# A four-layer transformer stack on eight cores: four VectorE jobs given away or shortened, weights loaded in short rows, and every engine's order of work rewritten

## The chip, the cores and the metric

The kernel runs on all 8 cores of one Trainium2 chip. Each core has five engines that run their own instruction streams and meet at semaphores: TensorE (PE in the profile, with its weight loads as PEld), VectorE (DVE), ScalarE (ACT), GpSimd (POOL) and SyncE (SP), which here only issues DMAs. The metric is the device time in microseconds (us) of the slowest core.

## What is computed

The input is a batch of 64 sequences of 128 rows with 256 features, and a context of the same shape. Four layers follow one another; the batch is independent, so each core takes 8 sequences.

```python
def reference(x, ctx_1024, mask_Bx1xSxS2_ff0, mask_Bx1xSxS2_fk0, ...):
    x = _L0_xattn_ref(x, ctx_1024, ...)   # self attention (causal), cross attention, MLP; LayerNorm after each
    x = _L1_xattn_ref(x, ctx_1024, ...)   # RMSNorm, rotary, 16 query heads on 4 key heads, gated MLP of width 1024
    x = _L2_xattn_ref(x, ctx_1024, ...)   # LayerNorm, 16 heads, residual
    x = _L3_xattn_ref(x, ctx_1024, ...)   # half-masked, clipped scores, 16 heads, residual, LayerNorm
    return x
```

In `_L0` a score column counts as unused beyond a length that is itself computed, which is why the kernel has a "penalty":

```python
lengths = jnp.sum(energy[:, :, 0, :] != 0, axis=-1)
energy = jnp.where(cols[None, None, None, :] >= lengths[:, :, None, None], -jnp.inf, energy)
```

In `_L3` a score is multiplied by `0.5 * mask + 0.5` before it is clipped to +-50.

## The kernel before

**Steps.** Attention number `a` (0 and 1 in the first layer, 2, 3 and 4 in the other three) of sequence `b` (0 to 7) is cut into named steps, written `name.a.u.b`, where `u` is one of four groups of heads. For each engine a string in `ORDERS` lists its steps in the order in which it runs them; the instruction stream is laid out from it, so an engine whose next step is not ready waits, and all that is behind it waits too. The eight sequences go through in two rounds of four (`G = 4` places in each buffer), and steps of several sequences are interleaved so that TensorE has matmuls of one while another is in its vector work. `BANKS` gives each step its PSUM bank.

**The steps that matter here.** For attentions 0, 1 and 3, `keys` and `queries` make the projections; `first_row` (attentions 0 and 1) makes the scores of the first query; `length_penalty` on VectorE turns them into `pen`, which TensorE adds into the scores at the head of `nat`. `nat` writes scores by query, VectorE takes their row maxima (`soft`, L1180), splits them in three bf16 `parts` (L1191, L1192), TensorE transposes these (`lift`, L684), VectorE copies the result from PSUM to `lifted` (`spread`, L1200), and TensorE adds it to the scores by key (`flip`, L656; `shift`, L692); ScalarE then takes exponentials (L854), `values` multiplies with V, `attended` normalizes, `zT` and `o` project. For attention 0 `causal_blocks` adds the causal masks `before_key` (in `nat`) and `after_query` (in `flip`), which GpSimd makes at the start, four instructions each. `down` ends the gated MLP; its statistics go to GpSimd (`rstd_4`), and `norm_x4` (L1308) writes the normalized rows that `tr.3` transposes. `mask4` (L1312) turns a mask into its factor for attention 4.

**Weights.** They are packed in one row of SBUF per partition. SyncE loads them in ten pieces (`LOADS`), one DMA each, so a DMA has 128 rows of 512 to 4096 floats; the later ones are issued when certain `keys` steps have begun (`keys_made`). TensorE waits in `ready` for 16 on the semaphore of the piece.

At its start TensorE also runs 14 matmuls whose output nobody reads (`stay_busy`, L730).

## Time and profile before

| | |
|---|---|
| median of 3 runs | 516.72 us (513.57, 516.72, 517.91) |
| the profiled execution, as timed | 518.26 us |
| its span on the slowest core (7), first to last instruction | 516.4 us |
| spans of the eight cores | 509.6, 513.5, 511.2, 515.6, 511.5, 515.4, 511.7, 516.4 us |
| busy on core 7: PE, PEld | 492.5 us (95%), 418.1 us (81%) |
| busy on core 7: DVE, ACT, POOL | 308.3 us (60%), 298.0 us (58%), 186.3 us (36%) |

The span is 1.9 us shorter than the execution's own time; that much lies around it. "Granted clock" is the share of full speed that TensorE was given: 1.00 is 2.4 GHz, 0.50 is 1.2 GHz. A wait marked "issue" is one for which the profile shows no releaser. The DMA queue named q1 carries the kernel's transfers, q8 and q14 ("instruction") carry the engines' own instructions.

### The profile page before, as it was taken

The page shows a single profiled execution, that of the slowest core. Times are in us where ns is not written, and L with a number is a line of the kernel's source. Part 1 is how long each engine was busy: PE and PEld are TensorE (multiplying, and loading weights), DVE is VectorE, ACT ScalarE, POOL GpSimd, SP SyncE. Part 2 cuts the span into 40 slices and gives each one's busy share as a digit, 9 for nine tenths or more (in the row PEclk, how much of TensorE's full clock was granted, in tenths as well). Part 3 has the DMA queues.
Part 4 walks back from the last instruction along what each step waited for, and adds up shares of the span by engine and source line. Part 5 has one row for each costly group of instructions (what it writes and reads, how often), then busy time and mean ns, then how long its engine had stood idle before and what let it go on. Part 6 is the DMA issues. An engine that isn't in the chain of part 4 may idle for free.

```text
span 516.4 us, 15306 instructions; the slowest of 8 cores (509.6 to 516.4 us)
## 1 busy us (share of the span) xinstructions
PE 492.5 (95%) x6294; PEld 418.1 (81%) x6294; DVE 308.3 (60%) x1035; ACT 298.0 (58%) x882; POOL 186.3 (36%) x362
## 2 busy tenths in 40 slices
PE   8799698999999999999999999999999999999993
PEld 5678586899798899888887887797989889798872
DVE  0577758896533334545688888876854263443476
ACT  2445255477785524567856755576577348537792
POOL 4212212578933301001512442556654524101072
PEclk9999889999999999999999999999999999999998
DMA  7465535000000100010000000000000000000001
GB/s 191 149 162 148 165 126 204 1 1 13 18 11 1 48 11 11 12 32 22 27 13 23 18 2 13 1 4 1 1 3 2 1 3 0 1 2 3 1 1 42
DMA packets 10309, 19.22 MB, mean 37 GB/s; under 512 B 1024, under 2 KB 8448, under 8 KB 9344
## 3 DMA queue, kind: packets, MB, share of 16 engines
q1 hardware_dynamic: 10240, 18.25, 11.8%
q8 instruction: 50, 0.82, 0.7%
q14 instruction: 19, 0.16, 0.1%
HBM read 17.20 MB, written 1.05 MB: 35 GB/s over the span
## 4 chain that ended last, share of the span: by engine, by line
PE 78%; DVE 12%; issue 3%; ACT 3%; POOL 2%; DMA 1%; SPq 0%; POOLq 0%; DVEq 0%
PE gen_ps L539 46%; PE gen_ps L531 9%; PE scores_ps L656 5%; PE scores_ps L634 5%; PE gen_ps L710 4%; DVE words L1180 4%; PE gen_ps L722 3%; PE scores_ps L630 3%; ACT probT L854 2%; PE scores_ps L692 1%; DMA consts<-consts_dram 1%; PE scores_ps L620 1%; POOL rstd L980 1%; DVE xs L1152 1%; PE scores_ps L648 1%
## 5 line engine op out<-in xcount | busy, mean ns | idle before, releaser
L539 PE MATMUL gen_ps<-actT,w_sb 128*128 128x128 f32 x1344 | 170.3, 279 | 4.9 <-issue 3.1
L539 PEld LDWEIGHTS gen_ps<-actT,w_sb 128*128 128x128 f32 x1344 | 161.3, 194 | 10.3 <-issue 5.7
L980 POOL TENSOR_TENSOR rstd<-ve,consts 128x1 f32<-128x1 f32 x56 | 32.5, 583 | 146.2 <-DVE ve L1142 113.7
L1180 DVE TENSOR_REDUCE words<-scores_ps 128x4 f32<-128x512 f32 x96 | 60.6, 682 | 39.5 <-PE scores_ps L634 39.4
L854 ACT ACTIVATE probT<-scores_ps 128x512 f32<-128x512 f32 x96 | 51.2, 606 | 40.1 <-PE scores_ps L692 40.1
L539 PE MATMUL gen_ps<-w_sb,actT 128*128 128x256 f32 x224 | 59.5, 389 | 1.0 <-ACT actT L917 0.7
L539 PE MATMUL gen_ps<-w_sb,wide 128*128 128x256 f32 x256 | 57.8, 381 | 0.0
L1067 POOL TENSOR_SCALAR prob<-prob,rden 128x128 f32<-128x128 f32 x128 | 45.8, 378 | 27.0 <-DVE rden L1240 27.0
L539 PEld LDWEIGHTS gen_ps<-w_sb,wide 128*128 128x128 f32 x256 | 47.6, 190 | 6.5 <-ACT wide L830 0.3
L861 ACT ACTIVATE prob<-prob,negmax 128x128 f32<-128x128 f32 x128 | 49.6, 395 | 5.5 <-DVE negmax L1170 5.5
L830 ACT ACTIVATE wide<-gen_ps 128x512 f32<-128x512 f32 x48 | 28.4, 598 | 29.9 <-PE gen_ps L710 20.9
L539 PEld LDWEIGHTS gen_ps<-w_sb,actT 128*128 128x128 f32 x224 | 38.9, 193 | 5.7 <-ACT actT L917 1.0
L1026 POOL TENSOR_SCALAR probT<-probT 128x512 f32<-128x512 f32 x32 | 19.6, 627 | 49.3 <-DVE probT L1177 49.3
L656 PE MATMUL scores_ps<-wide,plainT 32*128 32x256 f32 x512 | 35.3, 390 | 0.3 <-ACT wide L879 0.3
L1170 DVE CUSTOM_DVE_ANT_0 prob<-scores_ps,mask 128x128 f32<-128x128 f32 x128 | 28.6, 283 | 10.0 <-PE scores_ps L630 9.0
L710 PE MATMUL gen_ps<-probT,v 128*32 128x128 f32 x1024 | 34.2, 275 | 0.2 <-ACT probT L857 0.2
L710 PEld LDWEIGHTS gen_ps<-probT,v 128*32 128x32 f32 x1024 | 26.1, 109 | 5.7 <-issue 3.0
L634 PE MATMUL scores_ps<-plainT,wide 32*128 32x128 f32 x768 | 27.3, 279 | 0.0
L656 PEld LDWEIGHTS scores_ps<-wide,plainT 32*128 32x128 f32 x512 | 23.4, 184 | 4.5 <-issue 2.2
L879 ACT ACTIVATE wide<-gen_ps,head_bias,consts 128x128 f32<-128x128 f32 x64 | 24.1, 464 | 4.1 <-PE gen_ps L539 4.0
L634 PEld LDWEIGHTS scores_ps<-plainT,wide 32*128 32x128 f32 x768 | 23.6, 187 | 3.1 <-issue 2.8
L1053 POOL TENSOR_TENSOR wide<-wide 128x256 f32<-128x256 f32 x32 | 23.1, 745 | 6.5 <-DVE wide L1214 6.5
(125 smaller groups left out, 800.5 us busy)
## 6 DMA issues: line engine op xcount, KB each, us to landing
w_sb<-weights_dram SPq DMA_DIRECT2D x4, 1024.0 KB, 7.0
w_sb<-weights_dram SPq DMA_DIRECT2D x1, 2048.0 KB, 11.2
w_sb<-weights_dram SPq DMA_DIRECT2D x1, 1536.0 KB, 9.1
w_sb<-weights_dram SPq DMA_DIRECT2D x1, 1280.0 KB, 12.6
out_dram<-res SPq DMA_DIRECT2D x8, 128.0 KB, 1.7
w_sb<-weights_dram SPq DMA_DIRECT2D x3, 256.0 KB, 5.2
actT<-xT_dram SPq DMA_DIRECT2D x5, 128.0 KB, 2.6
rows_sb<-rows_dram SPq DMA_DIRECT2D x1, 640.0 KB, 6.9
```

Source lines behind the costliest of these rows:

```text
L531: last = nc.tensor.transpose(ps[:, k * P:(k + 1) * P], src, ident)
L539: last = nc.tensor.matmul(ps, lhsT(c), rhs(c), start=(c == 0), stop=(c == chunks - 1))
L634: last = nc.tensor.matmul(scores_ps[:, u, at], qT[rows, g, k // PAIR, k % PAIR, :], plainT[rows, g, k // PAIR, :], start=(a == 3), stop=Tr ...
L656: last = nc.tensor.matmul(scores_ps[:, u, c * PAIR * S:(c + 1) * PAIR * S], plainT[rows_of(u), g, c, :], qT[rows_of(u), g, c, :, :].rearra ...
L710: last = nc.tensor.matmul(ps[32 * k:32 * k + 32, u * S:(u + 1) * S], v16[:, b % G, HU * u + k, :], probT[:, slot, u, k, :], start=True, st ...
L830: release(nc.scalar.activation(dst, take(act, name, b)[:, 0:width], ACT.Copy), name, b)
L854: ins = nc.scalar.activation(probT[:, slot, u, :, :], scores_ps[:, u, :], ACT.Exp)
L861: ins = nc.scalar.activation(prob[:, u, k, :], prob[:, u, k, :], ACT.Exp, scale=-1.0, bias=negmax[:, u, k:k + 1], accum_out=den[:, u, k:k ...
L980: nc.gpsimd.tensor_tensor(dst, src, const("expo")[:, 0:width], ALU.pow)\
L1067: ins = nc.gpsimd.tensor_scalar(prob[:, u, k, :], prob[:, u, k, :], rden2[:, u, k:k + 1], 0.0, ALU.mult, ALU.add)
L1170: ins = nc.vector.tensor_tensor_reduce(out=prob[:, u, k, :], in0=ps[:, k, :], in1=mask1[:, g, :], scale=-1.0, scalar=3.4e38, op0=ALU.add, ...
L1180: ins = nc.vector.tensor_reduce(top[:, u, :], ps, AX.X, ALU.max, negate=True)
```

## The change

**VectorE's work.** (1) `spread`, 24 copies of 128x128 from PSUM to bf16, moves to ScalarE. (2) `norm_x4`, 8 norms of 128x256, moves to GpSimd, where it is two instructions: minus the mean into `below`, then add and multiply. (3) `mask4`, 8 small instructions, moves to GpSimd. (4) In `length_penalty` one of the two steps of 128x1 between the count and `pen` goes (16 instructions); the count begins at -1 and two constants change so that one multiply and minimum does for both.

**Weights.** Each of the ten pieces is cut into DMAs of at most 512 floats per partition. Three of the ten had that size; the other seven, of 2560, 3072, 2048, 4096, 2048, 2048 and 2048 floats, become 5, 6, 4, 8, 4, 4 and 4 DMAs.

**Waits.** `nat` of attention 0 waits for the first four of GpSimd's eight mask instructions, no longer for all eight.

**Order.** All strings of `ORDERS` but SyncE's and all of `BANKS` are new.

```diff
@@ -82,195 +82,193 @@
     "PE":
-        "queries.0.0.0 keys.0.0.0 keys.0.0.1 first_row.0.0.0 queries.0.0.1 nat.0.0.0 queries.0.0.2 flip.0.0.0 "
...
+        "queries.0.0.0 keys.0.0.0 first_row.0.0.0 queries.0.0.1 nat.0.0.0 keys.0.0.1 queries.0.0.2 lift.0.0.0 "
...
@@ -280,16 +278,31 @@
+PIECE = 512
+
+
+def pieces(first, last):
+
+    at, end = W_OFF[first][0], sum(W_OFF[last])
+    return [(x, min(x + PIECE, end)) for x in range(at, end, PIECE)]
+
+
+def landed(load):
+
+    name, first, last = next(l for l in LOADS if l[0] == load)
+    return 16 * len(pieces(first, last))
...
@@ -512,7 +526,8 @@
-                once(pe, sem(f"w_{load_of(w)}"), 16)
+                load = load_of(w)
+                once(pe, sem(f"w_{load}"), landed(load))
...
@@ -639,7 +654,7 @@
-                once(pe, sem("causal"), 2 * R)
+                once(pe, sem("causal"), R if mask is before_key else 2 * R)
...
@@ -863,6 +878,13 @@
+            def spread_parts(a, b):
+
+                ps = take(act, f"l{a}", b)
+                if SHIFTED[a, b]:
+                    once(act, sem("shifted"), SHIFTED[a, b])
+                release(nc.scalar.activation(lifted[:, :], ps[:, 0:P], ACT.Copy), f"l{a}", b)
...
@@ -1020,6 +1044,18 @@
+                elif name == "norm_x4":
+                    pool.wait_ge(sem("ve_4"), b + 1)
+                    nc.gpsimd.tensor_scalar(below[:, g:g + 1], mv[:, g, 0:1], -1.0, 0.0, ALU.mult, ALU.add)\
+                        .then_inc(sem("below"), 1)
+                    pool.wait_ge(sem("rstd_4"), b + 1)
+                    pool.wait_ge(sem("below"), b + 1)
+                    nc.gpsimd.tensor_scalar(zn[:, g, :], xs[:, g, :], below[:, g:g + 1], rstd[:, g, 0:1],
+                                            ALU.add, ALU.mult).then_inc(sem("n4"), 1)
+                elif name == "mask4":
+                    pool.wait_ge(*loaded("mask3", b))
+                    nc.gpsimd.tensor_scalar(fT[:, g, :], mask3[:, g, :], 0.5, 0.5, ALU.mult, ALU.add)\
+                        .then_inc(sem("factor4"), 1)
...
@@ -1108,17 +1144,15 @@
-                ins = nc.vector.tensor_scalar(nz[:, :], ps[:, 0:S], const("unused"), 0.0, ALU.not_equal, ALU.add,
+                ins = nc.vector.tensor_scalar(nz[:, :], ps[:, 0:S], const("unused"), -1.0, ALU.not_equal, ALU.add,
                                               accum_out=count[:, g:g + 1])
...
-                link(nc.vector.tensor_scalar(fill[:, g, 0:1], count[:, g:g + 1], 0.5, const("empty"), ALU.is_lt,
-                                             ALU.mult))
-                link(nc.vector.tensor_scalar(fill[:, g, 1:2], fill[:, g, 0:1], 1.0e10, const("base"), ALU.mult,
-                                             ALU.add))
+                link(nc.vector.tensor_scalar(fill[:, g:g + 1], count[:, g:g + 1], const("empty"), const("base"),
+                                             ALU.mult, ALU.min))
                 nc.vector.tensor_scalar(pen[:, g, :], const("iota"), count[:, g:g + 1],
-                                        fill[:, g, 1:2], ALU.is_ge, ALU.mult).then_inc(sem(f"pen_{a}"), 1)
+                                        fill[:, g:g + 1], ALU.is_gt, ALU.mult).then_inc(sem(f"pen_{a}"), 1)
...
@@ -1328,8 +1345,8 @@
                 def fetch(name, first, last):
-                    at, end = W_OFF[first][0], sum(W_OFF[last])
-                    sp.dma_start(w_sb[:, at:end], w_d[:, at:end]).then_inc(sem(f"w_{name}"), 16)
+                    for at, end in pieces(first, last):
+                        sp.dma_start(w_sb[:, at:end], w_d[:, at:end]).then_inc(sem(f"w_{name}"), 16)
```

TensorE's first rows, before. A row is one line's run of instructions, with what it writes and reads and how many; `gen_ps<-actT,w_sb` x4 with the x2 behind it is a `keys` step, x4 alone a `queries` step, `plainT,q0` is `first_row`.

```order
4 L539 MATMUL gen_ps<-actT,w_sb 128x128 x4
5 L539 MATMUL gen_ps<-w_sb,actT 128x256 x2
6 L539 MATMUL gen_ps<-actT,w_sb 128x128 x4
7 L539 MATMUL gen_ps<-w_sb,actT 128x256 x2
8 L539 MATMUL gen_ps<-plainT,q0 128x128 x2
9 L539 MATMUL gen_ps<-actT,w_sb 128x128 x4
10 L620 MATMUL scores_ps<-pen,pick 128x128 x16
11 L648 MATMUL scores_ps<-ident_b,before_key 128x4x32 x16
12 L634 MATMUL scores_ps<-plainT,wide 128x128 x16
13 L539 MATMUL gen_ps<-actT,w_sb 128x128 x4
14 L673 MATMUL scores_ps<-pick,pen 128x512 x4
```

The same place in the changed kernel:

```order
4 L554 MATMUL gen_ps<-actT,w_sb 128x128 x4
5 L554 MATMUL gen_ps<-w_sb,actT 128x256 x2
6 L554 MATMUL gen_ps<-plainT,q0 128x128 x2
7 L554 MATMUL gen_ps<-actT,w_sb 128x128 x4
8 L635 MATMUL scores_ps<-pen,pick 128x128 x16
9 L663 MATMUL scores_ps<-ident_b,before_key 128x4x32 x16
10 L649 MATMUL scores_ps<-plainT,wide 128x128 x16
11 L554 MATMUL gen_ps<-actT,w_sb 128x128 x4
12 L554 MATMUL gen_ps<-w_sb,actT 128x256 x2
13 L554 MATMUL gen_ps<-actT,w_sb 128x128 x4
14 L699 MATMUL gen_ps<-ident_b,words 128x128
15 L688 MATMUL scores_ps<-pick,pen 128x512 x4
```

The `keys` step of sequence 1 moved from ahead of the first `first_row` and `nat` to behind them.

ScalarE's first rows, before: `plainT` and `v16` are the copies of a `keys` step, `wide` those of a `queries` step.

```order
3 L837 ACTIVATE plainT<-gen_ps 128x256
4 L843 ACTIVATE v16<-gen_ps 128x16x16
5 L876 ACTIVATE wide<-gen_ps,consts 128x2x128 x2
6 L837 ACTIVATE plainT<-gen_ps 128x256
7 L843 ACTIVATE v16<-gen_ps 128x16x16
8 L876 ACTIVATE wide<-gen_ps,consts 128x2x128 x4
9 L945 ACTIVATE zn,total<-ctx_rms 128x256 x2
```

The same place in the changed kernel:

```order
3 L898 ACTIVATE wide<-gen_ps,consts 128x2x128 x2
4 L852 ACTIVATE plainT<-gen_ps 128x256
5 L858 ACTIVATE v16<-gen_ps 128x16x16
6 L898 ACTIVATE wide<-gen_ps,consts 128x2x128 x2
7 L969 ACTIVATE zn,total<-ctx_rms 128x256 x2
8 L886 ACTIVATE lifted<-gen_ps 128x128
9 L852 ACTIVATE plainT<-gen_ps 128x256
```

ScalarE now copies the first queries ahead of the first keys, and row 8 is the first `spread`.

TensorE's last rows, before: row 527 is the last `nat` (`nat.4.0.7`), `probT,v16` are `values` steps, `consts,wide` `attended`, `consts,zn` `zT`, `w_sb,actT` `o`.

```order
527 L656 MATMUL scores_ps<-wide,plainT 128x256 x8
528 L531 MATMUL gen_ps<-consts,zn 128x128 x2
529 L710 MATMUL gen_ps<-probT,v16 32x128 x16
530 L539 MATMUL gen_ps<-w_sb,actT 128x256 x2
531 L531 MATMUL gen_ps<-consts,wide 128x128 x4
532 L531 MATMUL gen_ps<-consts,zn 128x128 x2
533 L710 MATMUL gen_ps<-probT,v16 32x128 x16
534 L539 MATMUL gen_ps<-w_sb,actT 128x256 x2
535 L531 MATMUL gen_ps<-consts,wide 128x128 x4
536 L531 MATMUL gen_ps<-consts,zn 128x128 x2
537 L539 MATMUL gen_ps<-w_sb,actT 128x256 x2
```

The same place in the changed kernel:

```order
527 L671 MATMUL scores_ps<-wide,plainT 128x256 x8
528 L725 MATMUL gen_ps<-probT,v16 32x128 x16
529 L554 MATMUL gen_ps<-w_sb,actT 128x256 x2
530 L546 MATMUL gen_ps<-consts,wide 128x128 x4
531 L554 MATMUL gen_ps<-w_sb,actT 128x256 x2
532 L725 MATMUL gen_ps<-probT,v16 32x128 x16
533 L546 MATMUL gen_ps<-consts,zn 128x128 x2
534 L546 MATMUL gen_ps<-consts,wide 128x128 x4
535 L554 MATMUL gen_ps<-w_sb,actT 128x256 x2
536 L546 MATMUL gen_ps<-consts,zn 128x128 x2
537 L554 MATMUL gen_ps<-w_sb,actT 128x256 x2
```

The last `values` step (before row 533, now 532) stood behind the `zT` of sequence 6 and now stands ahead of it, and one `o` step more lies between the last `nat` and it.

## Rows read from the trace of the kernel before

**Rows 1.** the page, part 1: busy us and share of the span of each engine

```profile
PE 492.5 (95%) x6294; PEld 418.1 (81%) x6294; DVE 308.3 (60%) x1035; ACT 298.0 (58%) x882; POOL 186.3 (36%) x362
```

**Rows 2.** the answer on all cores: span and mean granted TensorE clock

```profile
core 0: 509.6 us, clock 0.995
...
core 6: 511.7 us, clock 0.995
core 7: 516.4 us, clock 0.989
```

**Rows 3.** stretches of core 7: busy us (instructions) by engine, clock, DMA share, GB/s

```profile
0.00:20.00 20.00, 14.62 (x130) 10.11 (x130) 4.85 (x15) 5.86 (x16) 9.13 (x19) 1.00 0.79 218
...
58.00:68.00 10.00, 6.82 (x57) 5.54 (x61) 3.93 (x16) 3.18 (x8) 2.42 (x5) 0.66 0.25 93
...
80.00:90.00 10.00, 8.27 (x144) 6.42 (x142) 8.21 (x27) 4.98 (x14) 3.73 (x6) 1.00 0.50 192
...
312.00:336.00 24.00, 22.14 (x347) 18.23 (x340) 20.35 (x56) 12.12 (x31) 9.38 (x17) 1.00 0.00 1
...
498.00:517.00 19.00, 9.72 (x113) 6.63 (x111) 13.01 (x34) 8.38 (x19) 7.73 (x13) 0.86 0.09 28
64.00:66.00 2.00, 2.00 (x9) 1.96 (x10) 0.00 (x0) 2.00 (x5) 0.00 (x0) 0.50 0.00 0
```

**Rows 4.** the same stretch of core 0

```profile
58.00:68.00 10.00, 9.52 (x172) 7.80 (x171) 8.65 (x28) 6.65 (x16) 3.18 (x6) 1.00 0.45 161
```

**Rows 5.** timeline of core 7's PE: start, us, what, [idle before <-releaser]

```profile
61.41 1.87 PE L539 MATMUL gen_ps<-actT,w_sb 128*128 128x128 f32 x8 [3.14 <-issue]
...
84.80 0.44 PE L531 MATMUL gen_ps<-consts,xs 128*128 128x128 f32 x2 [0.96 <-DVE xs L1152]
```

**Rows 6.** timeline of core 3's PE

```profile
52.47 0.28 PE L692 MATMUL scores_ps<-lifted,pick 32*128 32x128 bf16 x1 [2.88 <-issue]
```

**Rows 7.** DMA of core 3, 42 to 50 us: queues, and one issue

```profile
q1 hardware_dynamic: 664, 1.29, 72.3%
...
w_sb<-weights_dram SPq DMA_DIRECT2D x1, 1024.0 KB, 9.4
```

**Rows 8.** DMA of core 3, 50 to 52 us, the instruction queue

```profile
q8 instruction: 1, 0.02, 2.8%
```

**Rows 9.** DMA of core 0, 42 to 50 us, the instruction queue

```profile
q8 instruction: 2, 0.03, 2.1%
```

**Rows 10.** timeline of core 7's start

```profile
9.92 0.38 ACT L837 ACTIVATE plainT<-gen_ps 128x256 f32<-128x256 f32 x1 [6.25 <-PE gen_ps L539]
...
16.04 0.40 PE L648 MATMUL scores_ps<-ident_b,before_key 32*128 32x128 bf16 x16 [1.05 <-POOL after_query L1006]
...
20.01 0.40 PE L673 MATMUL scores_ps<-pick,pen 32*128 32x512 bf16 x4 [1.53 <-DVE words L1180]
```

**Rows 11.** groups by line: count | busy us, mean ns | idle before <-releasers

```profile
L1031 POOL TENSOR_SCALAR ctx_rms<-ctx,cmv,crstd 128x256 f32<-128x256 f32 x8 | 9.8, 1225 | 0.0
...
L1200 DVE CAST lifted<-gen_ps 128x128 bf16<-128x128 f32 x24 | 6.9, 289 | 6.4 <-PE gen_ps L684 6.3
...
L1074 POOL TENSOR_TENSOR res<-xs,rows_sb 128x256 f32<-128x256 f32 x8 | 5.8, 726 | 0.0
...
L1308 DVE TENSOR_SCALAR zn<-xs,mv,rstd 128x256 f32<-128x256 f32 x8 | 5.3, 657 | 3.2 <-POOL rstd L980 3.2
...
L1118 DVE TENSOR_SCALAR fill<-fill,consts 128x1 f32<-128x1 f32 x16 | 3.4, 214 | 0.6
...
L1312 DVE TENSOR_SCALAR mask<-mask 128x128 f32<-128x128 f32 x8 | 1.7, 218 | 0.0
```

**Rows 12.** timeline of core 7, VectorE beside GpSimd

```profile
325.82 0.73 POOL L995 TENSOR_TENSOR res<-zn,ctx_rms 128x256 f32<-128x256 f32 x1 [1.71 <-DVE zn L1134]
325.85 0.73 DVE L1192 TENSOR_TENSOR words<-words 128x16 f32<-128x16 f32 x1
```

**Rows 13.** timeline of core 7's tail

```profile
505.33 0.44 PE L531 MATMUL gen_ps<-consts,zn 128*128 128x128 f32 x2 [1.50 <-DVE zn L1131]
```

More of the change, by code:

```diff
@@ L282 @@
 BANKS = (
-    "0123102310231302130230210321123012012302302310312031203123102301230132301302312012302132013201301312"
-    "0320310231021201320312023102132012031233102130213021031203232303101101320210212312301301323123210321"
-    "0321302132013013210321302132013201210320132013201201321223023023032013201321320123121230120312032013"
-    "010131313103213023012301230320312302320202310231023103213021230123012032013021301230"
+    "0123012320321032103210321032130231230123320123102310231021032302310231021032031021320321302130213021"
+    "0303202013201202301202310013013213202130231023012301302310310130310310312012032023123123310231031230"
+    "1323123021302130210312310230120102310231021032012302310321032031203210231032310120113120312012023012"
+    "313210310213023102310231023012301203121320102313023012302130231320130102132013201320"
 )
@@ L415, in build @@
         count = sb("count", [P, G])
-        fill = sb("fill", [P, G, 2])
+        below = sb("below", [P, G])
+        fill = sb("fill", [P, G])
         pick = sb("pick", [P, R, P], bf16)
@@ L901, in scalar_program @@
                     exponentials(a, b, u)
+                elif name == "spread":
+                    spread_parts(a, b)
                 elif name == "queries":
@@ L1193, in three_parts @@
                     .then_inc(sem("parted"), 1)
-            def spread_parts(a, b):
-                ps = take(dve, f"l{a}", b)
-                if SHIFTED[a, b]:
-                    once(dve, sem("shifted"), SHIFTED[a, b])
-                release(nc.vector.tensor_copy(lifted[:, :], ps[:, 0:P]), f"l{a}", b)
             def rotate(u, b):
@@ L1244, in vector_program @@
                     three_parts(a, b)
-                elif name == "spread":
-                    spread_parts(a, b)
                 elif name == "first_row":
@@ L1305, in vector_program @@
                     statistics(xs[:, g, :], g, 1e-5, "ve_4")
-                elif name == "norm_x4":
-                    dve.wait_ge(sem("rstd_4"), b + 1)
-                    nc.vector.tensor_scalar(zn[:, g, :], xs[:, g, :], mv[:, g, 0:1], rstd[:, g, 0:1],
-                                            ALU.subtract, ALU.mult).then_inc(sem("n4"), 1)
-                elif name == "mask4":
-                    dve.wait_ge(*loaded("mask3", b))
-                    nc.vector.tensor_scalar(fT[:, g, :], mask3[:, g, :], 0.5, 0.5, ALU.mult, ALU.add)\
-                        .then_inc(sem("factor4"), 1)
                 elif name == "o":
@@ L1462, in shape_constants @@
              "sink": sin, "headq": (block[:, None] % PAIR == np.arange(PAIR)) * f(0.25),
-             "bd": block[:, None] == np.arange(8), "pick": (place % HU == np.arange(HU)) & (place < MARK + HU),
+             "bd": block[:, None] == np.arange(8), "pick": ((place % HU == np.arange(HU)) & (place < MARK + HU)) * np.where(marked, f(4), f(1)),
              "row": place + 32 * np.arange(R),
-             "empty": np.where(marked, f(-3.0e38), f(0.0)), "base": np.where(marked, f(MASKED), f(1.0)),
+             "empty": np.where(marked, f(3.0e38), f(0.0)), "base": np.where(marked, f(MASKED), f(1.0)),
              "unused": ~marked, "expo": np.full((P, 2), -0.5, f)}
```

368 rows, old and new, of the table ORDERS are left out of this document.

## The prediction, made before the changed kernel ran

> **What bounds the kernel now.** I read the page's busy times first: PE is busy for 492.5 of 516.4 us on core 7, VectorE for 60% [rows 1]. The change takes nothing from PE, so all it can win is PE's idle time, some 24 us, and time that PE runs at the lower clock. The spans of the cores come second: the slowest core, 7, needs 516.4 us, cores 0 and 6 with the same program 509.6 and 511.7 us, at a higher mean clock [rows 2]. Third, stretches of core 7 show where PE is idle: 5.4 us in the first 20, 3.2 in 58 to 68 at a mean clock of 0.66, 1.7 in 80 to 90, 1.9 in 312 to 336, and the tail from 498, where it is busy for 9.7 us [rows 3]. The other 420 us hold hardly any; a new order of steps has nothing to give there and could only lose.
>
> The stretch at 58 is what sets core 7 apart: core 0 is busy for 9.52 of those 10 us at full clock [rows 4]. The timeline names it: PE stands still for 3.14 us "issue", with no releaser [rows 5]; core 3 does the same for 2.88 us at another instruction, a few us earlier [rows 6]. In the 2 us from 64 PE has work all the time at clock 0.50, the 1.2 GHz level [rows 3]. So the wait costs twice.
>
> What was missing? Not a weight: the two stopped instructions have different inputs. On core 3 no packet of the instruction queue moves from 42 to 50 us, while a 1 MB weight DMA takes 9.4 us to land [rows 7]; one moves in the 2 us behind that [rows 8], and PE goes on. Core 0 gets two instruction packets in the same 8 us [rows 9] and shows no such wait. I read it as PE running out of instructions because their fetch stood behind long weight rows.
>
> **The change part by part.** The sum is made against the profiled execution, 518.26 us, 1.9 more than its span. It lies 1.5 above the median; the lowest run, 513.57, is just what core 6's 511.7 plus 1.9 would give, so I take the spread between runs for more or less of this stall.
>
> *Short rows.* The rows of the seven large pieces shrink from 8 to 16 KB to 2 KB each. The stall is worth 3.1 us on core 7, and the clock behind it: PE was busy for 6.8 us of 58 to 68 at a mean of 0.66 [rows 3], roughly 5 us at half speed, so 2.5 us of work lost. Together 5.6. Bounds: 0, if the rows' length is not the reason, and 5.6. Core 0, without it, stands at 6.8 less than core 7 and core 6 at 4.7, so I take 5.1 and leave 0.5 for a shorter wait. On SP the 25 more DMAs are queued ahead of later loads only, and the weights they delay by some us are needed tens of us later. Nothing of it on PE's path: 0.
>
> The Trainium skill ("DMA: Bandwidth & Descriptors", Queues, rings and completion order) says that a DMA engine takes turns between queues and drains a whole packet of several descriptors from one before it goes on. By that rule shorter rows shorten the turn that a fetch waits for, and the trace agrees as far as rows 7 to 9 go; were descriptors exchanged one by one, a fetch would hardly have waited before either, and the term would be 0.
>
> *The start.* PE's row `before_key` waited 1.05 us for all eight masks until 16.04; then PE waited 1.53 us for the row maxima at 20.01 [rows 10]. Now the first keys' copies, begun at 9.92 and 0.38 us each for 256 columns, free `first_row` at about 10.6, since the queries were copied earlier; `first_row` (0.6) and `queries` (1.1) end at 12.3. Four masks take half of the time from 9.6 to 16.0, so 12.8. The first scores then come 3 us earlier, and the `keys` step of sequence 1 and `queries` of sequence 2, some 3 us of matmuls, fill PE's wait for the maxima. PE's idle 5.4 us shrink by 1.05, 1.53 and part of 1.4 spent on the DMA and on `pen`, and grow by 0.7 at 9.9: 2.6 less. I take 2.2, because ScalarE's new `spread` stands in a queue there. Bounds 0.5 to 3.
>
> *VectorE's relief.* 24 spreads at 289 ns are 6.9 us, 8 norms at 657 ns 5.3, 8 masks at 218 ns 1.7, and 16 steps at 214 ns 3.4 [rows 11]: 17.4 us off VectorE, which counts only where PE waits for it. Two such places: at 84.80 PE waits 0.96 us for `xs` [rows 5] and 0.5 behind it for the copy of the same rows. Ahead of that `xs` VectorE did a penalty, a `spread` and the statistics in a row; the new order has the statistics ahead of the `parts` and no `spread`. I take 1.2 of the 1.7. In 312 to 336 VectorE is busy for 20.35 of 24 us [rows 3] and PE idle for 1.9, of which I take 0.9. Bounds for both together: a loss of 1, if the new order opens another gap, to a gain of 3.6.
>
> *What ScalarE and GpSimd get.* The trace shows no ScalarE copy of 128 columns to bf16; the 0.38 us for 256 columns [rows 10] bounds it from above, and VectorE's 289 ns are near. 24 of them on an engine at 58% [rows 1] wait behind other work now and then: a `shift` may be late by a tenth or two, and PE has the `flip` to do meanwhile. GpSimd's norm lies between the 657 ns that VectorE needs for it and the 1225 ns of GpSimd's nearest relative, which also takes two values per row [rows 11]; I take 0.8 us. It stands behind the residual add of 726 ns, so the rows for `tr.3` come 0.8 to 1.5 us later than before. PE's order covers that: between `down` and `tr.3` there are, by my estimate from the durations of the steps between, 3.7 us of matmuls in the tightest case (sequence 7) against a chain of 3.4 to 4.2. All of it together: 0.4 us lost, bounds 0 to 2.
>
> *The tail.* The last `values` waited for a `zT` ahead of it that waited 1.50 us for VectorE at 505.33 [rows 13]; `values` itself was free some 0.6 us earlier. It now stands ahead, and 1 us more of ready work lies behind the last `nat`. Against that, at the very end, the norm of sequence 6 stands ahead of that of sequence 7 on VectorE, 1 us of which half fills the wait for the last `rstd`. Net 0.8 won, bounds 0 to 1.5.
>
> **Sum.** 518.3 - 5.1 - 2.2 - 1.2 - 0.9 + 0.4 - 0.8 = 508.5. Without the stall core 6 would be the slowest: 511.7 + 1.9 - 4.7 = 508.9. Both ways some 508.5, or 1.6% under the median.
>
> **Rivals.** *A, the fetch waits as before.* For it: a transfer as a whole still takes as long, and a fetch that waits for all that is queued wins nothing. Against it: core 0 got its packets during the same load. Everything but the first term holds: from the median 516.7, 4.7 less, 512.0.
>
> *B, the new order leaks.* For it: each of four engine orders was rewritten, and PE ran for 420 us nearly without a gap, so any slip shows. The gains at 84, 312 and the tail go, and one to three new waits of 1 us, with perhaps a dip of the clock, come: 512 to 515.
>
> *C, slower: GpSimd in VectorE's way.* At 325.85 a 16-element VectorE step takes 0.73 us, although a 128x128 copy takes 0.29, exactly beside a 0.73 us GpSimd add [rows 12]. GpSimd gets 24 new instructions. If its norm costs the full 1.2 us and holds VectorE up or comes late for all 8 `tr.3`, each by more than PE's 3.7 us of cover can take, PE stops 8 times for 1.5 us and may lose the clock each time: 12 us and more against the gains, 518 to 524. It decides from a norm of about 2 us on; at 1.2 us only sequence 7 is uncovered. Norms fall where VectorE is idle for half of the time, which speaks against it.
>
> The Trainium skill ("SBUF — State Buffer", SBUF: two separate sides) says that a VectorE instruction with two SBUF inputs and a GpSimd instruction that reads SBUF share one port as a lock, and the second waits for the whole of the first. Row and rule agree on the step at 325.85; by the rule a moved job can cost VectorE as much as it frees, which is rival C.
>
> **How the numbers follow.** A measurement of this kernel tells about 1% from no change, here 511.6 and less. The forecast gets 0.62, A 0.16, B 0.14, C 0.08. A and B lie on both sides of 511.6: I count 0.08 of A and B as faster and 0.22 as the same. Faster 0.70, same 0.22, slower 0.08. The forecast's own range is 505 to 511.5; to leave out no more than two in ten it must take in most of A and B: 504.5 to 514.5.
>
> **What would show it.** The spans of all cores should lie within 3 us of each other at a clock of 0.995, with no "issue" wait over 1 us on PE between 40 and 70 us; if the odd cores keep one, the first term is wrong. The first `before_key` should run at about 13 instead of 16.04, and PE be idle for under 3.5 us in the first 20. VectorE's busy time should fall from 308 to about 291 us, ScalarE's rise by 7 to 9, GpSimd's by 8 to 14. PE's waits should name `xs` for under 1 us, and none should name GpSimd's norm. The forecast is wrong if instruction waits move rather than go, or if PE's idle time between 90 and 490 us, now about 3 us, grows to more than 5.

## The result, and the profile after

The changed kernel takes 506.98 us, the median of 4 runs (506.39 to 507.77), against 517.32 us for the kernel before (513.57 to 518.19, 4 runs). The ratio is 0.9838, with a 95% interval of 0.9804 to 0.9872: faster by 1.3 to 2.0%. The prediction was 508.5 us, with a range of 504.5 to 514.5. (A few executions, most of those of e4 below, ran on a die with a lower granted clock and took 3% and more longer; they are left out of every median and ratio here.)

The cores first. This answers to [rows 2]: each line is a core's span and its mean granted clock.

```profile
core 0: 504.6 us, clock 0.996
core 1: 504.1 us, clock 0.998
...
core 3: 504.6 us, clock 0.996
...
core 5: 504.3 us, clock 0.996
...
core 7: 504.1 us, clock 0.996
```

The odd cores, 3.9 to 6.8 us behind core 0 before, are level with it now. The profiled execution took 506.48 us. So core 7 won 12.3 us (516.4 to 504.1), and core 0, which had no stall, 5.0 (509.6 to 504.6).

The busy time of each engine, on the page (now that of core 3; core 7 has the same 488.7 for PE), in answer to [rows 1]:

```profile
PE 488.7 (97%) x6294; PEld 415.2 (82%) x6294; DVE 292.4 (58%) x979; ACT 303.2 (60%) x906; POOL 194.9 (39%) x386
```

VectorE has lost 15.9 us, ScalarE has gained 5, GpSimd 8.6. PE has the same matmuls, yet is busy for 3.8 us less on core 7; core 0, which had no stall, is busy for 0.7 us less (489.7 to 489.0), so some 3 us of the 3.8 are the half clock behind the stall. PE's idle time on core 7 has fallen from 23.9 to 15.4 us. Where, the stretches of core 7 tell, in answer to [rows 3]: length, then busy time of PE, PEld, DVE, ACT and POOL, then PE's clock, DMA share, GB/s.

```profile
0.00:20.00 20.00, 17.49 (x192) 12.17 (x193) 5.00 (x17) 6.38 (x17) 9.21 (x19) 1.00 0.76 218
58.00:68.00 10.00, 9.22 (x201) 7.68 (x195) 6.19 (x18) 5.73 (x14) 3.40 (x6) 1.00 0.58 161
80.00:90.00 10.00, 10.00 (x107) 8.87 (x109) 8.83 (x24) 5.10 (x15) 3.79 (x6) 1.00 0.29 96
312.00:336.00 24.00, 24.00 (x345) 21.39 (x335) 19.89 (x80) 15.60 (x55) 13.03 (x26) 1.00 0.01 2
```

The first 20 us have 2.5 us of idle PE instead of 5.4. The stretch from 58, which had a clock of 0.66, is at 1.00. The gaps at 80 to 90 and 312 to 336 are gone from these windows; part of them has only moved, as steps now stand elsewhere. Wider stretches, the same for both kernels on core 7, give idle PE of 6.13 and now 3.48 us in 0 to 40; 6.12 and 2.31 in 40 to 90; 0.94 and 0.75 in 90 to 300; 1.90 and 0.66 in 300 to 340; 0.19 and 0.19 in 340 to 480; 8.68 and 7.97 from 480 to the end. Core 7's start, in answer to [rows 10], PE's timeline:

```profile
10.38 0.68 PE L554 MATMUL gen_ps<-plainT,q 128*128 128x128 f32 x4 [0.84 <-ACT v L858]
11.39 1.16 PE L554 MATMUL gen_ps<-actT,w_sb 128*128 128x128 f32 x8 [0.33 <-DMA actT<-xT_dram]
12.48 0.40 PE L635 MATMUL scores_ps<-pen,pick 32*128 32x128 bf16 x16
12.72 0.39 PE L663 MATMUL scores_ps<-ident_b,before_key 32*128 32x128 bf16 x16
...
17.25 0.40 PE L688 MATMUL scores_ps<-pick,pen 32*128 32x512 bf16 x4
```

`before_key` runs at 12.72 instead of 16.04, and neither it nor the matmul behind the row maxima (L688, at 17.25 instead of 20.01) waits. The groups of moved work on core 0, in answer to [rows 11]: count, busy us, mean ns, idle before.

```profile
L886 ACT ACTIVATE lifted<-gen_ps 128x128 bf16<-128x128 f32 x24 | 6.7, 277 | 36.2 <-PE gen_ps L699 36.1
...
L1152 DVE TENSOR_SCALAR fill<-count,consts 128x1 f32<-128x1 f32 x16 | 4.4, 273 | 0.6
...
L1067 POOL TENSOR_SCALAR ctx_rms<-ctx,cmv,crstd 128x256 f32<-128x256 f32 x8 | 10.0, 1251 | 0.0
...
L1053 POOL TENSOR_SCALAR zn<-xs,below,rstd 128x256 f32<-128x256 f32 x8 | 4.4, 554 | 1.7 <-POOL below L1049 1.7
...
L1049 POOL TENSOR_SCALAR below<-mv 128x1 f32<-128x1 f32 x8 | 1.5, 192 | 0.0
```

The spread copy costs 277 ns on ScalarE, 289 on VectorE. GpSimd's norm is 554 ns, less than VectorE's 657; with its `below` (192) and the wait between the two (1.7 us over 8) a sequence costs 0.96 us. The penalty's one step takes 273 ns where two took 214 each. The 24 copies on ScalarE are 6.7 us, but neighbouring records overlap, and its busy time rose by only 5.

### The profile page after: what moved, and what is told of

Read it like the earlier page. It is cut to its first block, busy times and chain, and to the rows that moved or that the text cites. A ratio compares the mean times of both kernels' runs of the same rounds, so it can differ in the third digit from the quotient of the medians.

```text
span 504.6 us, 15316 instructions; the slowest of 8 cores (504.0 to 504.6 us)
## 1 busy us (share of the span) xinstructions
PE 488.7 (97%) x6294; PEld 415.2 (82%) x6294; DVE 292.4 (58%) x979; ACT 303.2 (60%) x906; POOL 194.9 (39%) x386
## 3 DMA queue, kind: packets, MB, share of 16 engines
HBM read 17.20 MB, written 1.05 MB: 36 GB/s over the span
## 4 chain that ended last, share of the span: by engine, by line
PE 79%; DVE 11%; POOL 4%; ACT 3%; DMA 1%; issue 1%; SPq 0%; ACTq 0%; DVEq 0%; POOLq 0%
PE gen_ps L554 46%; PE gen_ps L546 9%; PE gen_ps L725 5%; PE scores_ps L671 5%; PE scores_ps L649 4%; DVE words L1214 3%; PE gen_ps L737 3%; PE scores_ps L645 2%; POOL prob L1103 2%; DMA w_sb<-weights_dram 1%; PE scores_ps L707 1%; PE scores_ps L635 1%; DVE st L1174 1%; POOL rstd L1004 1%; ACT probT L869 1%
## 5 line engine op out<-in xcount | busy, mean ns | idle before, releaser
L554 PE MATMUL gen_ps<-actT,w_sb 128*128 128x128 f32 x1344 | 167.5, 277 | 1.7 <-ACT actT L845 0.8
L554 PEld LDWEIGHTS gen_ps<-actT,w_sb 128*128 128x128 f32 x1344 | 159.1, 192 | 7.3 <-issue 2.6
L1004 POOL TENSOR_TENSOR rstd<-ve,consts 128x1 f32<-128x1 f32 x56 | 34.0, 608 | 150.3 <-DVE ve L1176 100.2
L554 PE MATMUL gen_ps<-w_sb,actT 128*128 128x256 f32 x224 | 58.0, 384 | 1.2 <-ACT actT L941 0.7
L1211 DVE TENSOR_TENSOR probT<-scores_ps,mask 128x512 f32<-128x512 f32 x32 | 20.3, 683 | 20.0 <-PE scores_ps L671 17.3
L1317 DVE SCALAR_TENSOR_TENSOR wide<-wide,gen_ps 128x512 f32<-128x512 f32 x16 | 10.8, 682 | 34.4 <-ACT wide L996 34.4
L886 ACT ACTIVATE lifted<-gen_ps 128x128 bf16<-128x128 f32 x24 | 6.7, 277 | 36.2 <-PE gen_ps L699 36.1
## 6 DMA issues: line engine op xcount, KB each, us to landing
ctx_rms<-x_dram SPq DMA_DIRECT2D x1, 512.0 KB, 8.5
ctx<-ctx_dram SPq DMA_DIRECT2D x1, 512.0 KB, 8.8
rows_sb<-rows_dram SPq DMA_DIRECT2D x1, 512.0 KB, 6.9
```

The costliest lines, as they stand in the source:

```text
L554: last = nc.tensor.matmul(ps, lhsT(c), rhs(c), start=(c == 0), stop=(c == chunks - 1))
L1004: nc.gpsimd.tensor_tensor(dst, src, const("expo")[:, 0:width], ALU.pow)\
```

## The experiments

Twelve kernels ran, each beside the kernel before on the same chip. They came in three batches, in which the kernel before had medians of 517.1 (e1 to e4), 517.6 (e5 to e8) and 515.7 us (e9 to e12); kernels of different batches are therefore compared by their ratios. Line numbers in rows are those of each kernel.

| kernel | median us | ratio to before (95%) |
|---|---|---|
| the changed kernel | 506.98 | 0.9838 (0.9804 to 0.9872) |
| e1 before, short rows | 514.10 | 0.9941 (0.9919 to 0.9964) |
| e2 before, DMAs of few whole rows | 525.88 | 1.0156 (1.0134 to 1.0179) |
| e3 after, long rows | 507.05 | 0.9807 (0.9786 to 0.9828) |
| e4 after, old order | 524.3 | 1.0134 (1.0102 to 1.0166) |
| e5 after, jobs back on VectorE | 515.65 | 0.9971 (0.9950 to 0.9991) |
| e6 after, wait for all masks | 511.34 | 0.9895 (0.9866 to 0.9924) |
| e7 after, long rows, later loads | 507.59 | 0.9805 (0.9785 to 0.9825) |
| e8 before, earlier loads | 518.24 | 1.0018 (1.0004 to 1.0031) |
| e9 after, long rows, earlier loads | 511.06 | 0.9907 (0.9882 to 0.9933) |
| e10 after, norm twice | 507.83 | 0.9839 (0.9815 to 0.9864) |
| e11 as e4, norm on VectorE | 514.71 | 0.9978 (0.9957 to 0.9999) |
| e12 before, short rows, half the mask wait | 512.83 | 0.9938 (0.9915 to 0.9960) |

### Does the length of a row cause the stall?

**e1.** The kernel before with short rows.

```diff
-                    at, end = W_OFF[first][0], sum(W_OFF[last])
-                    sp.dma_start(w_sb[:, at:end], w_d[:, at:end]).then_inc(sem(f"w_{name}"), 16)
+                    for at, end in pieces(first, last):
+                        sp.dma_start(w_sb[:, at:end], w_d[:, at:end]).then_inc(sem(f"w_{name}"), 16)
```

> The kernel before with nothing changed but the weight fetch, which is cut into pieces of 512 columns (rows of 2 KB). Theory (long rows hold up the instruction fetch): the issue waits of 2 to 3 us on PE of cores 1, 3, 5 and 7 between 50 and 62 us go, the spans of the eight cores lie within 3 us of each other at a clock of 0.995, near the 509.6 to 511.7 of the undisturbed cores, and the time is 511.5 to 513, 0.9% less than before. Rival (the new order took the stall away, the rows did nothing): issue waits stay, 517. Rival (they go only in part): one core keeps a wait of over 1 us, 514 to 516.

Measured: 514.10 us, 3.0 less than the kernel before. No core has an issue wait of 0.7 us or more between 20 and 90 us, and the spans are 509.5 to 512.0. So short rows alone do take the stall away in the old order; at 1.1 us above the upper end of what I had expected, they are worth 3 us and not 5. The edit also changes when each part of a load moves, and e1 does not tell that from the length of a row.

**e2.** As many DMAs as with short rows, but each with few partitions and their whole rows.

```diff
+                    n = len(pieces(first, last))
+                    for k in range(n):
+                        lo, hi = P * k // n, P * (k + 1) // n
+                        sp.dma_start(w_sb[lo:hi, at:end], w_d[lo:hi, at:end]).then_inc(sem(f"w_{name}"), 16)
```

> The kernel before with each large load cut into as many DMAs as in the changed kernel, but along the partitions: a DMA holds few partitions with their whole rows of 8 to 16 KB. Theory (the length of a row counts): the odd cores keep issue waits of 2 to 3 us, time 516 to 518 as before. Rival (more and smaller DMAs are what lets the fetch through, whatever their rows): waits gone, 511.5 to 513.

Measured: 525.88, slower than before by 1.6%, and outside the theory's 516 to 518. Every core stalls, for 5.8 to 7.5 us at 72 to 76 us, and all but core 6 also for 1.0 to 2.1 us at 51 to 53. Core 0's PE timeline, and then two of its stretches:

```profile
66.66 1.05 PE L555 MATMUL gen_ps<-actT,w_sb 128*128 128x128 f32 x7
75.20 0.37 PE L555 MATMUL gen_ps<-actT,w_sb 128*128 128x128 f32 x1 [7.49 <-issue]
```

```profile
67.00:75.00 8.00, 0.71 (x7) 0.63 (x6) 1.03 (x4) 0.40 (x1) 0.00 (x0) 0.69 0.91 141
75.00:80.00 5.00, 4.80 (x46) 3.70 (x46) 2.35 (x7) 2.13 (x6) 1.28 (x2) 0.50 0.76 181
```

PE stops after the seventh of eight equal matmuls on the same operands, so no data is missing; every other engine soon stands still too. The queues of core 0 from 58 to 71.9 us, and then from 71.9 to 73 us, packets, MB and share:

```profile
q1 hardware_dynamic: 216, 1.68, 100.0%
```

```profile
q1 hardware_dynamic: 22, 0.15, 71.3%
q8 instruction: 1, 0.02, 9.3%
```

For 14 us the kernel's own transfers, weights and one load of `rows_sb`, took all of the queues' busy time, and no instruction packet moved. One moved as they thinned out, and PE went on 2 to 3 us later. This is the prediction's reading of [rows 5 to 8] in a cruder form: it is the instructions that PE waits for, and a load that holds them up. More DMAs alone do not help. The rows' length and the low rate of such DMAs, 141 GB/s with the queues 0.91 busy, are not told apart by e2. The Trainium skill ("DMA: Bandwidth & Descriptors", Queues, rings and completion order) has a DMA engine drain a packet of several descriptors from one queue before it turns to the next. The trace agrees that a fetch can stand behind weights, but q1 moved 216 packets in those 14 us, some 13 on each of the 16 engines, so one turn does not account for all of it; when that fetch was asked for, the trace does not show.

**e3.** The changed kernel with long rows.

```diff
-PIECE = 512
+PIECE = 1 << 20
```

> The changed kernel with its weight pieces as long as before (rows of 8 to 16 KB in one DMA per load), everything else as changed. Theory: the odd cores stop again for 2 to 3 us of issue somewhere between 40 and 65 us and run some us at clock 0.50; their spans rise from 504 to 508 to 511, the others stay at 504.5; time 510 to 513. Rival (the new order alone has moved the stall away): 506.5 to 507.5.

Measured: 507.05, the same as the changed kernel. This was the surprise: no core has an issue wait of 0.7 us or more between 20 and 90 us, and all spans are 503.7 to 505.0. In the changed order the short rows are worth nothing. Of the stall that the theory expected (510 to 513 us) nothing came back: what had taken it away here was the order.

### Why the new order does not stall

A load is issued when a certain `keys` step of PE has begun. If the stall needs a long load and PE's want of instructions at the same moment, moving the loads should make it come and go. `keys_made` gates the loads of o2, gate, down and the two behind them, and that of `mask1`. In e8 and e9 each waits for the `keys` step before its own; in e7 o2, gate, down and `mask1` wait for the step behind, and the last two loads stay where they were. The first line of it in e8 and e9:

```diff
-                keys_made(1, 0)
+                keys_made(0, 3)
```

**e8**, the kernel before with earlier loads:

> The kernel before, its rows long, with the loads of o2, gate, down and the two behind them each started by the keys step ahead of the one that started it. Theory (coincidence): the issue waits at 52 us on cores 1, 3 and 5 and at 61 us on core 7 go or move to other cores and times; time 512 to 519, with other cores the slow ones. Rival (a long load anywhere near costs the odd cores the same): waits of 2 to 3 us stay on the odd cores, 517.

Measured: 518.24. The issue waits are now on all eight cores, 0.7 to 2.6 us at 51 to 54 us; core 7's at 61.41 has moved to 53.53, and core 1 has a second one of 1.49 at 61.31. Core 2, free of it before:

```profile
49.84 0.39 PE L692 MATMUL scores_ps<-lifted,pick 32*128 32x128 bf16 x15
52.84 0.22 PE L692 MATMUL scores_ps<-lifted,pick 32*128 32x128 bf16 x1 [2.61 <-issue]
52.99 1.71 PE L539 MATMUL gen_ps<-actT,w_sb 128*128 128x128 f32 x8
```

It stops after the fifteenth of 16 matmuls, at the same instruction as cores 1, 3 and 5 had. The time is that of the kernel before, so the stall has changed cores and not gone.

**e7**, the changed kernel with long rows and later loads:

> The changed kernel with the long weight rows, and with the loads of o2, gate, down and the two behind them each started by the keys step that follows the one that started it (some 5 to 8 us later). Theory (the stall is a coincidence of a long load and the moment at which PE needs new instructions, and the new order had moved the two apart): issue waits of PE of over 1 us come back on some cores between 45 and 80 us, 509 to 513. Rival (the new order's instruction stream does not run short whatever the loads do): no issue wait, 506.5 to 507.5.

Measured: 507.59, no issue wait of 0.5 us or more on any core. The theory had expected some; later loads miss the moment too.

**e9**, the changed kernel with long rows and earlier loads:

> The changed kernel with long weight rows, and with the loads of o2, gate, down and the two behind them each started by the keys step ahead of the one that started it. In the kernel before, the same move spread the issue waits to all eight cores. Theory (coincidence of a long load with the moment at which PE needs instructions; the new order and the later loads both miss it): the earlier loads meet it again, issue waits of 0.7 to 2.6 us on PE at 45 to 60 us on several cores, 509 to 513. Rival (in the new order PE has more instructions in hand at every load): none, 506.5 to 507.5.

Measured: 511.06, by the ratios 1.0% more than e3 and e7, and five of eight cores stall, for 1.4 to 2.0 us at 48 to 50 us. Core 6's timeline, with the 2 us in which it stood:

```profile
49.96 0.38 PE L554 MATMUL gen_ps<-plainT,q 128*128 128x128 f32 x1 [1.96 <-issue]
```

```profile
48.00:50.00 2.00, 0.04 (x1) 0.04 (x1) 0.23 (x2) 1.59 (x4) 0.56 (x1) 1.00 0.54 221
```

What PE waits for shows when its matmuls are counted from the start to each stop. A stretch of core 3 of the kernel before, ended just ahead of its stop, then the same for core 6 of e9, core 7 of the kernel before, core 0 of e2 and core 0 of e4; the first number in brackets is the count:

```profile
0.00:52.40 52.40, 43.11 (x725) 33.17 (x725) 28.47 (x96) 20.87 (x53) 15.67 (x32) 0.99 0.62 160
0.00:49.90 49.90, 43.28 (x725) 33.41 (x725) 26.31 (x87) 24.07 (x61) 17.18 (x35) 1.00 0.73 209
0.00:61.35 61.35, 51.03 (x851) 39.50 (x852) 36.03 (x119) 25.19 (x63) 18.86 (x38) 1.00 0.62 171
0.00:75.10 75.10, 58.63 (x978) 45.46 (x979) 39.87 (x130) 29.50 (x73) 19.56 (x40) 0.97 0.76 149
0.00:82.80 82.80, 72.52 (x1231) 56.80 (x1231) 49.48 (x154) 40.34 (x103) 24.68 (x48) 1.00 0.72 178
```

Every issue wait of 0.3 us or more behind the first 20 us, 54 of them in all the profiled executions together, stands behind 344, 598, 725, 851, 978, 1105 or 1231 matmuls. Neighbours among these counts lie 126 or 127 apart, or twice that. The old order has a `shift` behind the 725th, the new one a `first_row`; the place in PE's stream is the same. So PE takes its instructions in blocks, and an issue wait is a block that is not there yet. The instruction queue fits: q8 moves 50 packets in either kernel, and 6294 matmuls in blocks of 126 to 127 are 50 blocks. The same counts hold on the cores that do not stop: core 0 of the changed kernel waits 0.32 us behind its 725th matmul.

So the stall is a coincidence: PE comes to the end of a block while a load is keeping the next one back. The order decides when a load starts against PE's own stream, and that a core stalls or not is settled within a few us. The changed kernel's order misses the moment. Whether its short rows would help if it did not is not shown, as no kernel had the new order, earlier loads and short rows together; they are no full cover, since e4, below, has short rows, and there cores 0 and 2 stop for 1.62 and 1.82 us of issue at 83 us.

### Order and jobs

**e4.** The changed code with every order and bank of the kernel before, the moved jobs put in near their changed places. GpSimd's string, for instance:

```diff
-prob_norm.2.1.3 down.3.0.0 prob_norm.2.0.3 norm_x4.3.0.0
+down.3.0.0 prob_norm.2.1.3 prob_norm.2.0.3 norm_x4.3.0.0
```

> The changed kernel (short rows, spread copy on ScalarE, two norm steps on GpSimd, shorter penalty, mask wait) with the order of steps and the banks of the kernel before on every engine; the moved jobs are put in at the place nearest to the changed order. Theory (the start and the tail are won by the order, worth 2.2 + 0.8 us, the relief of VectorE by the jobs, up to 2.1): 509.5 to 511.5. Rival (moved jobs carry nearly all beside the rows): 507 to 508.5. Rival (moved jobs without their order get in the way): over 512.

Measured: 1.3% slower than the kernel before, as the last rival had it, and 10 us slower than e1. Some 4 of these are the issue waits of cores 0 and 2 and the lower clock behind them (spans 522.2 and 522.3 with clocks of 0.989 and 0.988, the others 515.4 to 518.8); this one is core 0's:

```profile
82.92 0.48 PE L649 MATMUL scores_ps<-plainT,wide 32*128 32x128 f32 x2 [1.62 <-issue]
```

The rest is PE waiting for the moved jobs. Core 4, PE and then GpSimd:

```profile
156.29 1.95 PE L554 MATMUL gen_ps<-actT,w_sb 128*128 128x128 f32 x16
160.84 0.66 PE L546 MATMUL gen_ps<-consts,zn 128*128 128x128 f32 x2 [2.60 <-POOL zn L1053]
```

```profile
154.94 0.73 POOL L1110 TENSOR_TENSOR res<-xs,rows_sb 128x256 f32<-128x256 f32 x1
157.10 2.80 POOL L1103 TENSOR_SCALAR prob<-prob,rden 128x128 f32<-128x128 f32 x8 [1.43 <-DVE rden L1267]
159.87 0.19 POOL L1049 TENSOR_SCALAR below<-mv 128x1 f32<-128x1 f32 x1
160.24 0.55 POOL L1053 TENSOR_SCALAR zn<-xs,below,rstd 128x256 f32<-128x256 f32 x1 [0.18 <-POOL below L1049]
```

The norm takes 0.55 us but stands behind two `prob_norm` steps of 2.80 us, which waited 1.43 us for VectorE themselves. PE waits 2.60 us here, and 0.80, 0.59 and 0.50 in other sequences; for the spread copy on ScalarE it waits 1.69 and 0.44.

**e11.** As e4, the norm back on VectorE where it had stood.

```diff
-                elif name == "norm_x4":
-                    pool.wait_ge(sem("ve_4"), b + 1)
...
+                elif name == "norm_x4":
+                    dve.wait_ge(sem("rstd_4"), b + 1)
```

> The changed code in the order of the kernel before (524 in that form), but with the norm back on VectorE at its old place; spread copy still on ScalarE and mask step still on GpSimd. Theory (in the old order it is the norm behind the probability steps in GpSimd's queue that PE waited for, 2.6, 0.8, 0.6 and 0.5 us): these four waits go, the waits for the spread copy of 1.7 and 0.4 us stay, 515 to 520. Rival (the spread copy on ScalarE in the old order does most of the harm): 521 to 524. Rival (both together were the harm): 512 to 514.

Measured: 514.71 us, 0.9978 of before, where e4 was 1.0134. The difference is 1.6%, 8 us; it holds the norm's place and e4's issue waits, which e11 has on no core. On core 4, which had none in either, the spans are 517.8 and 511.9: 5.9 us for the norm's place in GpSimd's queue. The waits for `lifted`, 1.70 and 0.45 us, stay as expected. The time lies a little under the theory's 515 to 520, in a batch in which the kernel before was 1.4 us faster than in the first.

**e5.** The new order, with all three jobs back on VectorE.

```diff
-parts.1.0.0 first_queries.1.0.1
+parts.1.0.0 spread.1.0.0 first_queries.1.0.1
```

> The changed kernel (new order of all other steps, short rows, shorter penalty, mask wait) with the spread copy, the norm and the mask step back on VectorE: each spread copy stands in VectorE's order behind the parts and the steps whose matmuls precede its lift, each norm one step behind its down, each mask where it stood. With the kernel before with short rows (514.4: old order, jobs on VectorE) and the changed code in the old order (524: old order, jobs moved) it makes a square of order and jobs. Theory (the relief of VectorE is worth 1 to 2 us, the order the rest): 508 to 510. Rival (each order is made for its own placing of the jobs, and either half alone does harm): 512 or more, with new waits of PE for VectorE. Rival (the relief is worth nothing): 506.5 to 507.5.

Measured: 515.65, near the rival "either half alone does harm", with new waits of PE for VectorE. Core 4, PE and then VectorE:

```profile
180.74 0.44 PE L546 MATMUL gen_ps<-consts,zn 128*128 128x128 f32 x2 [1.89 <-DVE zn L1321]
```

```profile
179.40 0.69 DVE L1305 SCALAR_TENSOR_TENSOR wide<-wide,gen_ps 128x512 f32<-128x512 f32 x1 [9.51 <-ACT wide L987]
180.01 0.35 DVE L1325 TENSOR_SCALAR mask<-mask 128x128 f32<-128x128 f32 x2
180.28 0.41 DVE L1321 TENSOR_SCALAR zn<-xs,mv,rstd 128x256 f32<-128x256 f32 x1
```

VectorE was idle for 9.51 us and still late, because the norm stood behind a step (L1305) whose input from ScalarE was late. The square of the four, all with short rows: old order and jobs on VectorE 514.1 (e1), old order and jobs moved 524.3 (e4), new order and jobs on VectorE 515.7 (e5), both new 507.0. (e1 alone lacks the half mask wait and the shorter penalty; with the half wait its ratio does not change, see e12.) Neither half wins anything alone. I placed the jobs in e4 and e5 by a simple rule, and a better placing would cost less; that the halves are worthless by nature is not shown, only that a moved job without an order made for it loses more than it frees.

**e10.** GpSimd's norm done twice.

```diff
                     nc.gpsimd.tensor_scalar(zn[:, g, :], xs[:, g, :], below[:, g:g + 1], rstd[:, g, 0:1],
+                                            ALU.add, ALU.mult).then_inc(sem("n4x"), 1)
+                    pool.wait_ge(sem("n4x"), b + 1)
+                    nc.gpsimd.tensor_scalar(zn[:, g, :], xs[:, g, :], below[:, g:g + 1], rstd[:, g, 0:1],
```

> The changed kernel with GpSimd's norm done twice, the second behind the first: some 0.73 us more on GpSimd for each of 8 sequences, the result the same. Theory (the norm is covered by the matmuls between down and tr.3 in all sequences but 7, where it ends as PE needs it, and VectorE hardly meets it): PE waits 0.7 us longer in sequence 7 and at most 0.5 in one or two more, 507.5 to 508.5. Rival (GpSimd's norm holds VectorE up or is late everywhere): 0.7 us times 8 or more, 512 and over.

Measured: 507.83, ratio 0.9839, that of the changed kernel. Core 4 has two new waits, one as expected in sequence 7 and a small one before it:

```profile
378.88 0.44 PE L546 MATMUL gen_ps<-consts,zn 128*128 128x128 f32 x2 [0.30 <-POOL zn L1056]
...
459.75 0.44 PE L546 MATMUL gen_ps<-consts,zn 128*128 128x128 f32 x2 [0.80 <-POOL zn L1056]
```

The second norm ends 0.66 us behind the first, so the rows come 5.3 us later over the eight sequences, and the spans are 0.6 to 1.5 us longer than those of the changed kernel, about what the two waits add up to. In this order GpSimd's norm is covered, and VectorE does not pay for it either: its busy time on core 4 is 292.3 us, against 292.8 in the changed kernel.

### The mask wait

**e6** puts the wait for all eight masks back; **e12** gives the half wait to the kernel before with short rows.

```diff
-                once(pe, sem("causal"), R if mask is before_key else 2 * R)
+                once(pe, sem("causal"), 2 * R)
```

> The changed kernel with the wait of the first before_key matmul put back from four masks to all eight. Theory (this wait was worth 1 us at the start, the more so as the keys now come 3 us earlier): the first scores wait until about 16, the filler matmuls take up part of it, time 508 to 509.5. Rival (the wait for the row maxima or the filler covers it): 507.

> The kernel before with short weight rows (514.4) and, besides, the wait of the first before_key matmul cut from eight masks to four, in the old order. Theory (in the old order this wait is 1.05 us and no dip of the clock follows, so it is worth 1.05 at most): 513.3 to 514.4. Rival (it is worth the 4.9 us that putting it back cost in the new order): 509.5.

Measured: e6 511.34, against 507.59 for e7 in the same batch, which runs like the changed kernel: 3.8 us by the medians and 4.7 by the ratios, where the theory had 1 to 2.5. Core 4 of e6, PE's timeline, and then two stretches, with the second of them for core 5 as the last line:

```profile
15.85 0.61 PE L663 MATMUL scores_ps<-ident_b,before_key 32*128 32x128 bf16 x16 [2.71 <-POOL after_query L1030]
16.25 2.03 PE L649 MATMUL scores_ps<-plainT,wide 32*128 32x128 f32 x32
18.21 2.08 PE L554 MATMUL gen_ps<-actT,w_sb 128*128 128x128 f32 x8
```

```profile
10.00:16.00 6.00, 2.15 (x37) 1.83 (x40) 0.98 (x4) 2.29 (x8) 5.28 (x9) 0.89 1.00 307
16.00:20.00 4.00, 4.00 (x56) 3.77 (x49) 1.65 (x3) 0.00 (x0) 0.43 (x3) 0.50 0.58 189
16.00:20.00 4.00, 3.81 (x57) 3.39 (x49) 2.87 (x7) 0.00 (x0) 0.19 (x1) 1.00 0.67 217
```

PE waits 2.71 us and then runs at 0.50: eight matmuls take 2.08 us that take 1.06 at full clock. Core 5 waited 2.31 us for the same mask and kept the full clock. Its span is 2.7 us longer than in e7 (507.2 and 504.5), core 4's is 5.4 us longer (509.6 and 504.2): the wait costs some 2.7 us, and a dip of the clock behind it doubles that. In the old order the same wait was 1.05 us on core 7 [rows 10], and PE's clock in the stretch from 16 to 20 us stayed at 1.00. e12 has 0.9938 against e1's 0.9941: nothing measurable, though the two intervals leave room for the theory's 1.05 us. In e1 the wait for xT, 1.61 to 2.02 us, had already taken the mask's place on cores 0, 3 and 4. (e12's 512.83 us lies under the theory's 513.3, in the faster third batch.)

## Why the prediction was right, and which step was not

Sign, size and range were right: 508.5 predicted, 506.98 measured. One of its steps was not, and that its term came out is luck. By its own steps, on core 7:

| term | predicted | the trace of core 7 |
|---|---|---|
| stall and clock | -5.1 | -6.9 (3.14 wait gone, 3.8 less busy, of which some 0.7 also on core 0) |
| start | -2.2 | -2.65 (idle PE in 0 to 40) |
| xs gap | -1.2 | -0.7 (what is left of 3.81 in 40 to 90) |
| 312 to 336 | -0.9 | -1.2 (300 to 340) |
| ScalarE and GpSimd | +0.4 | -0.2 (90 to 300, 340 to 480) |
| tail | -0.8 | -0.7 (from 480) |

The terms add up to 12.3 us for core 7, against 9.8 predicted. The execution itself became 11.8 us shorter (518.26 to 506.48), as cores 0 and 3 now end last.

**The step that failed is "Short rows".** It put the end of the stall down to the rows' length. In the old order short rows do end it (e1), but not in the changed kernel: with long rows it is as fast (e3). I had compared the load and the fetch within the old order, and had not asked what the order does to the moment of each; "a new order has nothing to give there" was said of the 420 quiet us, but it gave most just where a stall had been. Had the rows been the only cure, e1's 3.0 us would have been the term. Its size, 5.1, was too small for the stall on core 7: I had 3.1 for the wait and 2.5 for the clock, less 0.5 for a shorter wait that did not stay, and the half clock cost some 3 us. That the rows were the wrong cause does not show in the sum, as the stall went all the same: the right number came by the wrong way. Rival A, "the fetch waits as before", did not come, for a reason that I did not name.

**Start.** `before_key` at 12.72 against a predicted 12.8, and both waits gone as forecast. The half mask wait was priced at its row, 1.05; in the new order it is worth about 4 (e6), because without it the first scores, now ready 3 us earlier, meet a wait of 2.3 to 2.7 us on seven cores, and a dip of the clock on six of them.

**VectorE's relief.** Both gaps shrank, the one for `xs` to 0.55 us on cores 0 and 3, a little less than forecast, the one at 312 a little more. The saved 17.4 us were 15.9 in the trace; 0.9 of the difference is the penalty's remaining step, which grew from 214 to 273 ns. ScalarE's busy time rose by 5 us, not by 7 to 9.

**ScalarE and GpSimd.** The lower bound for GpSimd's norm, 657 ns, was no bound: it took 554. With `below` 0.96 us stands against the 0.8 taken. The cover of 3.7 us in sequence 7 held just so, with one 0.3 us wait on a weight load; e10 shows how little hangs on it. ("None should name GpSimd's norm" was missed by that one wait.)

**Rival C** named the right danger by the wrong mechanism. I had it decide by the norm's duration and the port. e10 lengthened the norm and little happened; e4 left it at 0.55 us and put it behind 2.80 us of other work, and PE waited 2.60. The place in the queue decides. The Trainium skill ("SBUF — State Buffer", SBUF: two separate sides) would have a VectorE instruction with two SBUF inputs wait for a whole GpSimd instruction; [rows 12] agree, but in e10 eight more norms on GpSimd left VectorE's busy time as it was, and PE named GpSimd's own result for the 1 us that they cost, so that rule sets nothing here.

**Rival B**, a leaking new order, did not come: 90 to 300 and 340 to 480 lose no more than before.

**Open.** The trace does not name the engine that a packet of q8 is for; that it is PE is read from the fixed counts and the 50 packets. Why one core stalls and its neighbour does not within the same few us, why DMAs of few whole rows hold a fetch for 14 us, and why e4 stalls in spite of short rows, is not settled; nor is whether e1 won by the length of its rows or by the moment at which they moved. An order made for the jobs on VectorE was not tried.

## What to carry to other kernels

A stop of an engine in the middle of a run of equal instructions, marked "issue", while a long load is under way and no instruction packet moves, points to a fetch standing behind data. Count the engine's instructions up to the stop: if other cores and other orders stop at the same counts, it is the fetch. Then move the load's start or cut its rows, and test with the load moved both ways, since a kernel that happens to miss the moment shows nothing. Price a moved job by its place in the new queue and not by its duration. Judge a wait by what PE's clock does behind it as well: 1 us cost nothing measurable here, 2.3 us cost core 5 of e6 2.7, and 2.7 us cost its core 4 5.4.

## What the runs showed of the hardware

TensorE's waits for instructions came at fixed counts of its own stream, 126 or 127 matmuls apart with their weight loads, whatever the order of steps, and lasted up to 7.49 us while bulk loads filled the DMA queues.

GpSimd's per-row norm is twice as fast as add and multiply (L1053, 554 ns) as it is as subtract and multiply with the same shape (L1067, 1251 ns), and then faster than VectorE's (657 ns); the kernel's extra `below` of 192 ns buys that. Whether the operation alone makes this difference was not tried by itself. Granted clock was 0.996 to 0.998 on all eight cores while PE was busy for 97% of the span.
